# Gated cross-attention block on eight cores: reordering of K's rotation and of one step's matmuls, scalar loads moved, value weights split finer

**Profiler page.** One profiled execution on the slowest core, in us unless ns is written; L12 is line 12 of the kernel. 1 busy time (PEld: TensorE's weight loads), 2 busy tenths in 40 slices (PEclk: granted clock), 3 DMA queues, 4 the chain that ended last, 5 costly groups with the idle time before them and its releaser, 6 DMA issues.

```text
span 321.0 us, 5016 instructions; the slowest of 8 cores (295.3 to 321.0 us)
## 1 busy us (share of the span) xinstructions
PE 313.5 (98%) x1963; PEld 202.3 (63%) x1963; DVE 246.1 (77%) x341; ACT 213.2 (66%) x360; POOL 3.3 (1%) x10
## 2 busy tenths in 40 slices
PE   8799999999999999999999999999999999998996
PEld 3344788888878576586675687667554444454655
DVE  2576787799996987777778889899968738479762
ACT  3563485699985986876885997999968536271200
POOL 0000100000000000000000000000000000000000
PEclk9988888888888888888888999999999999999999
DMA  6998587625487784983763995995979997950011
GB/s 161 314 320 300 209 314 245 173 111 81 151 218 159 245 150 114 236 167 104 204 164 129 202 190 163 214 211 131 267 215 202 203 276 270 324 206 0 2 65 67
DMA packets 43096, 60.01 MB, mean 187 GB/s; under 512 B 34752, under 2 KB 35392, under 8 KB 37824
## 3 DMA queue, kind: packets, MB, share of 16 engines
q1 hardware_dynamic: 43072, 59.68, 68.5%
HBM read 50.24 MB, written 1.05 MB: 160 GB/s over the span
## 4 chain that ended last, share of the span: by engine, by line
PE 79%; DMA 14%; DVE 2%; ACT 2%; SPq 1%; issue 0%; DVEq 0%
PE psum L846 26%; PE psum L848 26%; PE psum L847 26%; DMA raw<-w_pieces 12%; DMA raw<-wv_units 2%; DVE w_s L559 2%; ACT w_s L390 2%; PE psum L912 1%; SPq L325 1%; DVE xt_s L603 0%; ACT w_s L384 0%; SPq L312 0%; SPq L308 0%; ACT xt_s L416 0%; DVE x_s L817 0%
## 5 line engine op out<-in xcount | busy, mean ns | idle before, releaser
L559 DVE SCALAR_TENSOR_TENSOR w_s<-raw,w_s 128x2048 f16<-128x2048 f32 (+2 forms) x49 | 101.4, 2070 | 21.6 <-ACT w_s L390 15.2
L390 ACT ACTIVATE w_s<-raw 128x2048 f16<-128x2048 f32 x40 | 76.1, 1903 | 21.7 <-DMA raw<-w_pieces 21.5
L846 PE MATMUL psum<-xt_s,w_s 128*128 128x256 f16 x256 | 75.5, 295 | 0.0
L847 PE MATMUL psum<-xt_s,w_s 128*128 128x256 f16 x256 | 75.5, 295 | 0.0
L848 PE MATMUL psum<-xt_s,w_s 128*128 128x256 f16 x256 | 75.5, 295 | 0.0
L848 PE MATMUL psum<-w_s,o_s 128*128 128x512 f16 x128 | 49.9, 390 | 0.0
L847 PE MATMUL psum<-w_s,o_s 128*128 128x512 f16 x128 | 49.9, 390 | 0.0
L846 PE MATMUL psum<-w_s,o_s 128*128 128x512 f16 x128 | 49.9, 390 | 0.0
L440 ACT ACTIVATE e_s<-e_s,row_bias 128x256 f32<-128x256 f32 x64 | 31.5, 495 | 0.0
L647 DVE TENSOR_TENSOR e_s<-e_s,mask_t 128x1024 f32<-128x1024 f32 x16 | 19.6, 1223 | 15.3 <-ACT e_s L429 15.3
L848 PEld LDWEIGHTS psum<-xt_s,w_s 128*128 128x128 f16 x256 | 27.0, 105 | 4.9
(11 more groups left out here) (111 smaller groups left out, 479.9 us busy)
## 6 DMA issues: line engine op xcount, KB each, us to landing
raw<-w_pieces SPq DMA_DIRECT2D x40, 1024.0 KB, 10.1
raw<-wv_units SPq DMA_DIRECT2D x7, 512.0 KB, 11.0
x_s<-x SPq DMA_DIRECT2D x1, 1024.0 KB, 16.4
ctx_raw<-ctx_units SPq DMA_DIRECT2D x3, 256.0 KB, 10.0
out_x<-x_s SPq DMA_DIRECT2D x3, 256.0 KB, 2.1
ag_raw<-gate_a SPq DMA_DIRECT2D x1, 548.0 KB, 11.7
raw<-wv_units SPq DMA_DIRECT2D x2, 256.0 KB, 4.6
bt_raw<-b_up SPq DMA_DIRECT2D x1, 512.0 KB, 13.1
```

Of the source, the lines that this page charges most:

```text
L390: nc.scalar.activation(piece(n, 0), raw[:, n % NRAW, :], ACT.Copy, scale=WS).then_inc(w_hi, 1)
L559: nc.vector.scalar_tensor_tensor(low, src, scale, high, ALU.mult, ALU.subtract).then_inc(low_set, 1)
L846: mm(dst, st_hi, mv_hi, start=start, stop=False)
L847: mm(dst, st_hi, mv_lo, start=False, stop=False)
```

**Starting point.**

| what | value |
|---|---|
| time, median of 2 runs | 324.05 us (322.04 to 326.05) |
| the profiled execution's own time | 322.75 us |
| its span, slowest core (core 7) | 321.0 us |
| spans of the eight cores | 295.3 to 321.0 us |
| TensorE matmul busy, core 7 | 313.5 us, 98% |
| VectorE busy, ScalarE busy, core 7 | 246.1 us (77%), 213.2 us (66%) |
| chain that ended last | PE 79%, DMA 14%, VectorE 2%, ScalarE 2% |
| granted TensorE clock | 0.994 to 1.000 on cores 0 to 5, 0.906 and 0.907 on cores 6 and 7 |

**Computes.**

```python
def apply_rope(x):                       # x * cos + rotate_half(x) * sin
    ...
q = (query @ Wq).reshape(b, t, h, d)     # 32 heads of 128
k = (key @ Wk).reshape(b, t, kv_h, d)    # 8 heads of 128
v = (value @ Wv).reshape(b, t, kv_h, d)
q = apply_rope(q)
k = apply_rope(k)
...
logits = jnp.einsum('btkgd,bTkd->bkgtT', q, k).astype(jnp.float32)
logits = logits * ATTN_MULT
logits = MAX_ATTN_VAL * jnp.tanh(logits / MAX_ATTN_VAL)
logits = jnp.where(m, logits, -1e+30)
weights = jax.nn.softmax(logits, axis=-1).astype(query.dtype)
attn = jnp.einsum('bkgtT,bTkd->btkgd', weights, v)
attn = attn.reshape(b, t, h * d)
return attn @ Wo
...
x = x + jnp.tanh(g_xattn[0]) * _L0_xattn_ref(_layernorm(x, axis=-1), ctx_4096, ctx_4096, mask, Wq, Wk, Wv, Wo)
x = x + jnp.tanh(g_ffn[0]) * _L0_ffn_ref(_layernorm(x, axis=-1), W_base, b_base, W_gate, W_thr, b_thr, A, B)
return x
```

**Modification.** Seven things are moved or cut finer; no arithmetic is added or left out.

- Wv rows 1 and 2 are each split in two halves of 512 columns (each is still one load), and TensorE waits for a half at a time.
- The first two parts of the context are loaded from ScalarE's queue; the rest stays on SyncE's.
- The three single-number loads (the two gates and the threshold bias) are issued after step 5's transposing DMA. Before, the gates were loaded behind the first pieces, and the bias ahead of the last ones. The functions on them move to the end of step 7.
- In steps 0, 2 and 3, VectorE splits one piece between the two products of K's rotation. Before, it did so behind the rotation's sum.
- K's own halves are made at the end of these steps.
- In step 4, TensorE computes AV ahead of the queries.
- The waits are adapted to this.

```diff
--- before.py
+++ after.py
@@ -109,9 +109,12 @@
 
 CTX_PARTS = ((0, 1), (1, 2)) + tuple((c, c + 2) for c in range(2, DC, 2))
 WV_UNITS = ((0, 0, D // 2), (0, D // 2, D)) + tuple((c, 0, D) for c in range(1, DC))
+WV_SPLITS = tuple((c, a, a + D // 2) for c in range(3) for a in (0, D // 2)) + tuple((c, 0, D) for c in range(3, DC))
 
 OUT_PARTS = (((0, 512), (512, 1024)), ((0, 512), (512, 768), (768, 1024)))
 LEAD = 6
+VALUES_FIRST = 4
+SCALARS = 5
 
 
 def ctx_unit(ctx_units, i):
@@ -125,6 +128,11 @@
     c, a, b = WV_UNITS[u]
     first = (c * D + a) * P
     return wv_units[first:first + (b - a) * P].rearrange("(p d) -> p d", p=P)
+
+
+def wv_splits_through(c, end):
+
+    return sum((cs, b) <= (c, end) for cs, _, b in WV_SPLITS)
 
 
 def at_least(eng, sem, value):
@@ -189,7 +197,6 @@
         bt_raw = sb(late, "bt_raw", [P, D], F32)
         bt = sb(late, "bt", [P, 2, D], F16)
         bias_row = sb(late, "bias_row", [P, D], F32)
-        thr_bias = sb(late, "thr_bias", [P, 8], F32)
         xn2 = sb(late, "xn2", [P, T, D], F32)
         gsm = sb(late, "gsm", [P, T, 64], F32)
         hw = sb(late, "hw", [P, T, E * R], F32)
@@ -299,13 +306,14 @@
             def load_piece(n):
 
                 if n - NRAW < K0:
-                    sp.wait_ge(wv_lo, CPP * (n - NRAW + 1) + 1)
+                    sp.wait_ge(wv_lo, wv_splits_through(CPP * (n - NRAW + 1) - 1, D))
                 else:
                     sp.wait_ge(w_lo, split_count(n - NRAW))
                 sp.dma_start(raw[:, n % NRAW, :], w_pieces[n - K0, :, :]).then_inc(raw_in[n % NRAW], 16)
 
             for i, (c0, c1) in enumerate(CTX_PARTS):
-                sp.dma_start(ctx_raw[:, c0:c1, :], ctx_unit(ctx_units, i)).then_inc(ctx_in[i], 16)
+                if i >= 2:
+                    sp.dma_start(ctx_raw[:, c0:c1, :], ctx_unit(ctx_units, i)).then_inc(ctx_in[i], 16)
                 for u, (c, a, b) in enumerate(WV_UNITS):
                     if c0 <= c < c1:
                         cols = slice((c % CPP) * D + a, (c % CPP) * D + b)
@@ -315,8 +323,6 @@
             sp.dma_start(x_s[:, :, :], x).then_inc(x_in, 16)
             sp.dma_start(tab[:, :], tables).then_inc(tab_in, 16)
             load_piece(K0 + 1)
-            sp.dma_start(gates[:, 0:1], g_xattn.partition_broadcast(P)).then_inc(g_in, 16)
-            sp.dma_start(gates[:, 1:2], g_ffn.partition_broadcast(P)).then_inc(g_in, 16)
             def transpose_weights(s):
 
                 sp.wait_ge(p_hi, HPP * T * (s + 1))
@@ -331,6 +337,10 @@
                 load_piece(n)
             for s in range(NS):
                 transpose_weights(s)
+                if s == SCALARS:
+                    sp.dma_start(gates[:, 0:1], g_xattn.partition_broadcast(P)).then_inc(g_in, 16)
+                    sp.dma_start(gates[:, 1:2], g_ffn.partition_broadcast(P)).then_inc(g_in, 16)
+                    sp.dma_start(gates[:, 6:7], b_thr.partition_broadcast(P)).then_inc(g_in, 16)
                 for n in range(loaded, min(pieces_split_in(s)[-1] + 1 + NRAW, SMALL_LOADS)):
                     load_piece(n)
                     loaded = n + 1
@@ -341,7 +351,6 @@
             sp.dma_start(ag_raw[:, :, :], gate_a).then_inc(ag_in, 16)
             sp.dma_start(bt_raw[:, :], b_up).then_inc(bt_in, 16)
             sp.dma_start(bias_row[:, :], b_base.partition_broadcast(P)).then_inc(bias_in, 16)
-            sp.dma_start(thr_bias[:, 0:1], b_thr.partition_broadcast(P)).then_inc(bias_in, 16)
             for n in range(SMALL_LOADS, NPIECE):
                 load_piece(n)
             for t in range(T):
@@ -372,15 +381,20 @@
 
         @block.scalar
         def _(act):
+            for i, (c0, c1) in enumerate(CTX_PARTS[:2]):
+                act.dma_start(ctx_raw[:, c0:c1, :], ctx_unit(ctx_units, i)).then_inc(ctx_in[i], 16)
+
             def context_high(i):
                 cs = slice(*CTX_PARTS[i])
                 act.wait_ge(ctx_in[i], 16)
                 nc.scalar.activation(ct[:, 0, cs, :], ctx_raw[:, cs, :], ACT.Copy).then_inc(ct_hi, 1)
 
-            def wv_high(u):
-                c, a, b = WV_UNITS[u]
+            def wv_high(j):
+                c, a, b = WV_SPLITS[j]
                 i, cols = c // CPP, slice((c % CPP) * D + a, (c % CPP) * D + b)
-                act.wait_ge(wv_in[u], 16)
+                for u, (cu, first, end) in enumerate(WV_UNITS):
+                    if cu == c and first <= a < end:
+                        act.wait_ge(wv_in[u], 16)
                 nc.scalar.activation(piece(V0 + i, 0)[:, cols], raw[:, i, cols], ACT.Copy, scale=WS).then_inc(wv_hi, 1)
 
             def piece_high(n):
@@ -460,9 +474,9 @@
 
             for i, (c0, c1) in enumerate(CTX_PARTS):
                 context_high(i)
-                for u, (c, _, _) in enumerate(WV_UNITS):
+                for j, (c, _, _) in enumerate(WV_SPLITS):
                     if c0 <= c < c1:
-                        wv_high(u)
+                        wv_high(j)
             piece_high(K0)
             v_high(0)
             v_high(1)
@@ -474,8 +488,6 @@
             piece_high(PLACE["q", 0])
             swap_halves("k", 0)
             piece_high(PLACE["q", 1])
-            act.wait_ge(g_in, 32)
-            nc.scalar.activation(gates[:, 2:4], gates[:, 0:2], ACT.Tanh).then_inc(tanh_g, 1)
             k_high(0)
             piece_high(PLACE["q", 2])
             swap_halves("q", 0)
@@ -496,16 +508,19 @@
                     piece_high(n)
                 if s < NS:
                     exponentials(s)
-                if s in K_TURN_STEPS:
-                    k_high(K_TURN_STEPS[s])
                 if s + 2 < NS:
                     swap_halves("q", s + 2)
                 if s < NS:
                     weights_high(s)
+                if s in K_TURN_STEPS:
+                    k_high(K_TURN_STEPS[s])
                 if 2 <= s < NS + 2:
                     o_high(s - 2)
                 for n in pieces_split_in(s + 1)[:-1] if s < LAST else ():
                     piece_high(n)
+                if s == SCALARS + 2:
+                    act.wait_ge(g_in, 48)
+                    nc.scalar.activation(gates[:, 2:4], gates[:, 0:2], ACT.Tanh).then_inc(tanh_g, 1)
 
 
             for n in range(pieces_split_in(LAST + 1)[0], B0):
@@ -524,7 +539,7 @@
                 act.wait_ge(gmax, t + 1)
                 nc.scalar.activation(G[:, 0:E], hg_bank(t)[:, E * R:E * R + E], ACT.Exp, bias=G[:, 9:10],
                                      scale=1.0 / WS).then_inc(gexp, 1)
-                nc.scalar.activation(G[:, 10:11], hg_bank(t)[:, E * R + E:HGW], ACT.Tanh, bias=thr_bias[:, 1:2],
+                nc.scalar.activation(G[:, 10:11], hg_bank(t)[:, E * R + E:HGW], ACT.Tanh, bias=gates[:, 7:8],
                                      scale=0.5 / WS).then_inc(gexp, 1)
 
             def hwt_high(t):
@@ -558,10 +573,10 @@
             def scaled_low(low, src, scale, high, low_set):
                 nc.vector.scalar_tensor_tensor(low, src, scale, high, ALU.mult, ALU.subtract).then_inc(low_set, 1)
 
-            def wv_low(u):
-                c, a, b = WV_UNITS[u]
+            def wv_low(j):
+                c, a, b = WV_SPLITS[j]
                 i, cols = c // CPP, slice((c % CPP) * D + a, (c % CPP) * D + b)
-                dve.wait_ge(wv_hi, u + 1)
+                dve.wait_ge(wv_hi, j + 1)
                 scaled_low(piece(V0 + i, 1)[:, cols], raw[:, i, cols], WS, piece(V0 + i, 0)[:, cols], wv_lo)
 
             def piece_low(n):
@@ -603,15 +618,19 @@
                     nc.vector.tensor_tensor(xt_part(n, f, 1), tr_bank(n, f).rearrange("p (c t) -> p c t", c=4),
                                             xt_part(n, f, 0), ALU.subtract).then_inc(xt_lo, 1)
 
-            def rope(matrix, i):
+            def rope(matrix, i, parts=("cos", "sin")):
 
                 u = TURN[matrix, i]
                 two, wide = "p (h t) -> p h t", [P, HPP, S]
                 src, a, b = (v.rearrange(two, h=HPP)
                              for v in (rope_bank(ORDER[matrix, i]), ra[:, u % 2, :], rb[:, u % 2, :]))
                 dve.wait_ge(swapped, u + 1)
-                nc.vector.tensor_tensor(a, src, cos.unsqueeze(1).broadcast_to(wide), ALU.mult).then_inc(rope_a, 1)
-                nc.vector.tensor_tensor(b, b, sin.unsqueeze(1).broadcast_to(wide), ALU.mult).then_inc(rope_b, 1)
+                if u >= 2 and TURNS[u - 2][0] == "k":
+                    dve.wait_ge(k_lo, TURNS[u - 2][1] + 1)
+                if "cos" in parts:
+                    nc.vector.tensor_tensor(a, src, cos.unsqueeze(1).broadcast_to(wide), ALU.mult).then_inc(rope_a, 1)
+                if "sin" in parts:
+                    nc.vector.tensor_tensor(b, b, sin.unsqueeze(1).broadcast_to(wide), ALU.mult).then_inc(rope_b, 1)
 
             def rope_sum(matrix, i):
                 u = TURN[matrix, i]
@@ -685,9 +704,9 @@
             done[0] += 1
             for i, (c0, c1) in enumerate(CTX_PARTS):
                 context_low(i)
```

(34 more changed lines are left out.)

**Predicted.** The prediction took TensorE to bound the kernel, timed by core 7 at a mean granted clock of 0.907. It summed 324.05 - 0.8 - 0.4 = 322.85 and gave 322.7 us, range 318.0 to 326.5.

**Outcome.** Run time went down by 7.6%.

| | before | after |
|---|---|---|
| all executions | 322.0 to 327.0 us (10), median 326.4 | 301.5 to 351.6 us (11), median 323.3 |
| executions with every core at full clock | none (all took 322.0 us or more) | 301.50, 301.77, 301.85 us |
| ratio of the compared runs | | 0.924, 95% interval 0.9206 to 0.9275 |
| slowest core of the profiled execution | 321.0 us, clock 0.907 | 299.7 us, clock 1.000 |
| TensorE matmul busy on it | 313.5 us | 288.5 us |

By this ratio the kernel is 7.6% faster. The executions of before that are compared all contain cores whose TensorE clock was lowered, those of after do not, as none of the kernel before ended with all cores at full clock. Most executions after still contain lowered cores too (8 of 11), so the two medians differ by only 1%.

A forecast was written before the change was run, and what follows sets the result against it.

The forecast's parts named there:

- the one on the granted clock: Core 7's TensorE clock, 0.81 from 20 to 160 us; lasting some 15 us longer would bring time near 326 us.
- The 2.1 us wait at the start: Core 7's wait for Wv row 1: first half ready 1.0 us earlier, up to 0.5 us more; 0.8 us kept.
- AV first and K's reordering: Aimed at waits like core 1's 1.8 us between 60 and 130 us; nothing for core 7, which has none.
- The threshold's load: Its 0.59 us leaves SyncE's queue ahead of the last pieces, whose loads feed the chain; counted as 0.4 us.

The follow-up runs named there:

- the start alone: Kernel before with only Wv rows 1 and 2 in halves and the context's first two parts on ScalarE's queue: 298.67 to 300.13 us undisturbed, others 324.5 to 325.1 us.
- the first set of executions: Executions shared by the kernel before, the whole change, only its start changed, and only its later parts changed; the kernel before took 321.17 to 326.18 us.
- the steps alone: Kernel before with K's reordering, AV first in step 4 and single-number loads in step 5: 299.44 to 301.13 us undisturbed, others 321.1, 321.5 and 352 us.

**Why the prediction was wrong.**

The prediction was 322.7 us, 318.0 to 326.5, with no change beyond 2%. The time compared is 301.5 us, a ratio of 0.924. The median of all 11 executions after, 323.3 us, is close to the forecast by luck: most of them were still lowered at the start of the kernel, which no term of the sum describes.

**The step that failed** is the one on the granted clock. The prediction took the 0.907 of core 7 for a condition of the chip, which might last longer but which the change could not touch, and set the whole sum on it. How often the clock is lost depends on what the kernel does. The kernel before lost TensorE's clock in some cores in every one of 46 executions whose clocks are known, and took 321.2 us or more in all of them; the kernel after kept it on all eight cores in 4 of 18, at 300.3 to 301.9 us. The prediction also took core 7, which has no wait in step 4, as the measure of what the reordering brings, and so left out what the 1.8 us wait of the other cores does to the clock.

**Main cause.** The kernel before loses the clock at two places, each time for about 159 us at 0.81: at 16 us, some 4 us behind TensorE's wait for Wv row 1 at the start, and at 103 us, some 4.5 us behind the end of its wait of 1.6 to 1.8 us for a weight piece in step 4. The change takes the second away. With that wait in place (the kernel before, or with only its start changed), 67 of 216 pairs of neighbouring cores were lowered once in the way that a trace ties to 103 us, told by spans of 322 us or more at a mean clock of 0.907. In the four kernels that had it cut to 0.6 us or less it was none of 148, with six of these pairs not decided: they ran at 0.815 to 0.889 for most of their span and nothing places where that began. AV first in step 4, done alone, made five of six executions undisturbed, at 298.5 to 300.6 us, and the ratio of 0.919 (0.916 to 0.923) by itself. The whole change without it had the pause at 0.6 us too, by K's reordering, and no such pair among its seven lowered ones. With the kernel before kept as it was and only this wait filled by 15 matmuls whose products are thrown away, none of 28 lowered pairs was of that kind (here told at 323 us), where 23 of 61 were beside it. So the later lowering needs the pause and the new start of TensorE, and not the order of the work; the pause is not enough by itself, as most cores that had it kept their clock. The other lowering, at the start, remains, and most executions after still take 320.7 to 324.4 us.

The Trainium skill, page "TensorE: Matmul & The Clock Gate", section "Seeing it yourself", describes a limiter of peak current that takes a die to 13/16 of the clock, 1.95 GHz, once a third core of it runs dense matmuls, and holds it while the load lasts. The level agrees: 0.81 in every lowered stretch. The rest differs here, and the measurement decides: in the trace of before, cores 6 and 7 were at 0.81 from 16 to 175 us, while on the same die core 4 from 17 us on, and core 5 from 21 us on, ran matmuls as densely at 1.00, and the clock of 6 and 7 came back in the middle of dense matmuls. Stretches of core 4, then of core 5:

```profile
17.00:27.00 10.00, 10.00 (x48) 4.53 (x47) 6.83 (x9) 5.06 (x6) 0.68 (x1) 1.00 1.01 331
```

```profile
18.00:19.00 1.00, 1.00 (x3) 0.30 (x2) 1.00 (x1) 0.66 (x1) 0.00 (x0) 0.50 1.01 346
27.00:37.00 10.00, 10.00 (x65) 6.18 (x64) 8.68 (x14) 5.22 (x6) 1.07 (x2) 1.00 0.88 324
```

Core 5 had waited 2.20 us, to 16.05 us, and then ran at 0.50 (1.2 GHz) until about 21 us. That short drop is another thing than the 0.81, and its span was 298.2 us all the same.

**The 2.1 us wait at the start.** The prediction counted 0.8 us for splitting Wv rows 1 and 2 in halves and moving two context loads. With the start alone changed, cores at full clock took 295.58 us instead of 296.58 us, 1.0 us less. With the rest of the change added, beside the same executions of before, 0.6 us was left (0.9981, interval 0.9963 to 0.9998), and over all sets nothing (0.9997, 0.998 to 1.001). With the whole change but AV first, in another set, it was 296.06 us instead of 296.21 us. On cores lowered at the start, for which the sum was made, it was likewise 318.3 us instead of 319.7 us with the start alone changed, and 320.0 us after against 319.8 us before with the whole change. So the size of the term was seen in one set, with the start alone, and in the whole change it was lost. The waits themselves were cut: over the start, up to 20 us, the eight cores waited 0.9 to 2.6 us for pieces of Wv before, and 0 to 1.7 us after. On core 0 of after (start, us, idle before in brackets):

```profile
9.11 0.39 PE L867 MATMUL psum<-w_s,ct 128*128 128x512 f16 x1 [0.35 <-DVE w_s L574]
13.53 0.38 PE L867 MATMUL psum<-w_s,ct 128*128 128x512 f16 x1 [0.34 <-DVE w_s L574]
```

where before had one wait of 1.14 us, to 11.73 us. The first key matmul came at 29.61 us instead of 29.92 us, and the first logits at 53.56 us instead of 53.59 us: later waits for split pieces took most of the 0.3 us back.

**AV first and K's reordering.** The prediction gave them nothing. This is right at equal clock: the later parts of the change with the start left as before gave 0.9997, AV first alone 296.18 us against 296.21 us. On core 0 one wait of 1.8 us turned into four of 1.6 us together. VectorE is busy for 12.0 of the 12.4 us of step 4 before on that core (the third number of busy times is VectorE's), and moving work within it only moves the wait.

```profile
95.62:108.05 12.43, 10.60 (x79) 7.56 (x78) 11.98 (x17) 11.23 (x22) 0.00 (x0) 1.00 0.94 230
```

For the time of the slowest core it is wrong, by the clock.

**The threshold's load, 0.4 us.** The prediction counted this for taking the load of the threshold bias out of SyncE's queue ahead of the last weight pieces. It was not seen: from the first logits matmul of step 15 to the end core 0 took 84.28 us before and 84.34 us after. So the 0.6 us of issue on SyncE's queue was worth nothing on this core.

**Open.** Why a pause costs the clock on some cores and not on others that pause as long; whether the lowering at the start follows the wait for Wv row 1, which no kernel here removed wholly; and why it was more frequent in some sets than in others. Shortening that wait did not make it rarer: in the first set of executions, 14 of 60 pairs were lowered at the start in the two kernels with the start changed, by their spans, and 21 of 100 in those without. The fall of the clock at 103 us was traced only in the kernel with the start alone; for the other kernels its place is read from the spans.

**What to carry to other kernels.**

When cores of one execution differ by 20 us at granted clocks of 1.00 and 0.91, look up in the trace where the clock fell and what TensorE did in the 5 us before; a pause of under 2 us there was tied to a loss of 27 us here, and cutting it to 0.6 us can be worth far more than its own length, even where it is worth nothing at equal clock. Compare kernels core by core at equal clock as well as by the slowest core, or a change worth nothing at equal clock looks like 8%, and the reverse. In a stage where VectorE is busy throughout, reordering moves a wait but does not remove it.

**What the runs showed of the hardware.**

- The granted clock of TensorE fell from 1.00 (2.4 GHz) to 0.81 for about 159 us (161 us in one pair with the wait filled), from 16 to 175 us or from 103 to 262 us, and returned at full load. It fell on two or four of eight cores in the four traces that caught it, always by pairs of neighbours.
- A lowering at the start made a core about 24 us longer (319 to 321 us in two traces of the kernel before), one at 103 us about 27 us (322.1 to 322.8 us on four cores of the one trace that has it; 322 to 325 us by the spans ascribed to it).
- After waits of 2.0 to 2.2 us at the start, three cores in the traces ran at 0.50 (1.2 GHz) for about 3.5 us and then at 1.00. Other cores had waits as long without it.
- Two executions of the kernel with the steps alone took 352 us, with cores at a mean clock of 0.815 to 0.821; one of the kernel after took 351.6 us at 0.816, and one of the kernel before 351.8 us at 0.817, so it is not peculiar to the change.
- Fifteen matmuls of 256 columns, put where TensorE waited, cost nothing at full clock (1.0000, interval 0.997 to 1.0025).
